# A gated cross-attention decoder: the links of the first feed-forward block redone, its filler dealt out in halves and quarters

### What does this kernel compute?

```python
x = x + tanh(g_xattn[0]) * L0_xattn(layernorm(x), ctx)     # 16 heads of 128, 4 key/value heads, output through Wo
x = x + tanh(g_ffn[0])   * L0_ffn(layernorm(x))
x = x + tanh(g_xattn[1]) * L1_xattn(layernorm(x), ctx)     # 16 heads of 16
x = x + tanh(g_ffn[1])   * L1_ffn(layernorm(x))            # 2 shared and 32 routed experts, 6 per token

def act_quant(x):                       # per token, to 8 bits
    scale = 128 / clip(max(abs(x)), 1e-5)
    return clip(round(x * scale), -128, 127) / scale
def L0_ffn(x, w_gate, w_up, w_down):    # 256 -> 1024 -> 256, weights rounded to -1, 0, 1 times one scale
    inter = silu(act_quant(x) @ w_gate.T) * (act_quant(x) @ w_up.T)
    return act_quant(fwht(inter)) @ w_down.T     # fwht: Walsh-Hadamard transform over 1024, times 1024 ** -0.5
```

### Which lines change?

- `heads_out` takes one key/value group (4 heads) at a time. The 128 partitions of its PSUM bank hold the two halves of the features, 128 columns each, for the sum over all heads; before, they held the sums of heads 0 to 7 and of heads 8 to 15, 256 columns each. Groups 0 and 2 come inside the last `values`, group 1 right behind it, group 3 last. The residual is two independent operations of 128 features.
- The normalised tokens are no longer written before they are quantised: the scale is multiplied by the root once, and one operation quantises. `xn_ready` counts to 3 instead of 4.
- The transposed intermediate lies in two banks, each with its own semaphore step. ACT copies the odd half of each, and DVE's first butterfly reads the even half from PSUM. The factor 1024 ** -0.5 is in the matrix. The first half of the last butterfly releases two of the four products.
- `values1` can be cut in quarters; the filler is placed anew. Its sum is the same. `keys1_low(3)` moves behind the normalised tokens.

```diff
-GATE_BANKS, UP_BANKS, Z_BANKS, ZT_BANKS = (0, 4), (1, 5), (5, 4), (0, 2)
+GATE_BANKS, UP_BANKS, IT_BANKS, Z_BANKS, ZT_BANKS = (0, 4), (1, 5), (2, 0), (5, 4), (0, 2)
...
+        def inter_columns(m):
+
+            return ps[IT_BANKS[m]][:, 0:2 * P].rearrange("p (j a s) -> p j a s", a=2, s=TP)
...
             values1_out(0)
             keys1_high(0)
-            values1_out(1)
             act.wait_ge(xqt_done, 1)
             act.copy(xqT[:, :, :], psb[4][:, 0:KC * TP].rearrange("p (c s) -> p c s", c=KC)).then_inc(xqt_copied, 1)
+            values1_out(1)
             act.wait_ge(deq_ready, 1)
             for m in range(2):
                 act.wait_ge(gu_done, m + 1)
                 act.activation(sg[:, part(m)], ps[GATE_BANKS[m]][:, 0:HF // 2], ACT.Silu, scale=deq[:, 0:1]).then_inc(silu_done, 1)
-            act.wait_ge(it_done, 1)
-            act.mul(iT[:, :, :, :], ps[2][:, :].rearrange("p (j a s) -> p j a s", a=2, s=TP), float(F0) ** -0.5
-                    ).then_inc(it_copied, 1)
-            values1_out(2)
+            for m in range(2):
+                act.wait_ge(it_done, m + 1)
+                act.copy(iT[:, 2 * m:2 * m + 2, 1, :], inter_columns(m)[:, :, 1, :]).then_inc(it_copied, 1)
             keys1_high(1)
             act.preload_act_table(ACT.Exp)
+            values1_out(2)
             keys1_high(2)
             values1_out(3)
...
-                        heads_out(range(HPG))
+                        heads_out(0)
+                        heads_out(2)
                 for r in range(PAIRS - TSETS, PAIRS - 1):
                     product(r)
                 product(PAIRS - 1).then_inc(o_done, 1)
 
-            def heads_out(ns):
-
-                for n in ns:
-                    pe.wait_ge(wo_in[n // HPG], 32)
-                    pe.wait_ge(o_copied, (NH // 2 + n) // HPG + 1)
+            def heads_out(gk):
+
+                t = gk % 2
+                pe.wait_ge(wo_in[t], 32)
+                pe.wait_ge(o_copied, gk + 1)
+                for j in range(HPG):
                     for k in range(2):
-                        hd = n + k * NH // 2
-                        mm = pe.matmul(ps[0][k * TP:(k + 1) * TP, 0:H], oT[:, hd, :], wo[:, 1 - n // HPG, k, n % HPG, :], start=n == 0,
-                                       stop=n == NH // 2 - 1)
+                        mm = pe.matmul(ps[0][k * TP:(k + 1) * TP, 0:P], oT[:, gk * HPG + j, :], wo[:, 1 - t, gk // 2, j, k * P:(k + 1) * P],
+                                       start=gk == 0 and j == 0, stop=gk == NKV - 1 and j == HPG - 1)
                 return mm
...
-            def values1(i, first=0, last=2):
+            def values1(i, first=0, last=2 * KC):
 
                 if i == 0:
                     pe.wait_ge(wl_split, 1)
                 elif first == 0:
                     pe.wait_ge(v1_copied, i)
-                for cc in range(first, last):
+                for quarter in range(first, last):
+                    cc, kc = divmod(quarter, KC)
                     cols = slice(cc * CH, (cc + 1) * CH)
-                    for kc in range(KC):
-                        for m, (t, w) in enumerate(THREE(chi, clo, wl_hi, wl_lo)):
-                            mm = pe.matmul(ps[3][:CH, cc * H:(cc + 1) * H], t[:, i, kc, cols], w[:, kc, H:],
-                                           start=kc == 0 and m == 0, stop=kc == KC - 1 and m == 2)
-                if last == 2:
+                    for m, (t, w) in enumerate(THREE(chi, clo, wl_hi, wl_lo)):
+                        mm = pe.matmul(ps[3][:CH, cc * H:(cc + 1) * H], t[:, i, kc, cols], w[:, kc, H:],
+                                       start=kc == 0 and m == 0, stop=kc == KC - 1 and m == 2)
+                if last == 2 * KC:
                     mm.then_inc(v1_done, 1)
...
-            values1(0, 0, 1)
-            heads_out(range(HPG, NH // 2)).then_inc(wo_done, 1)
-            values1(0, 1, 2)
+            heads_out(1)
+            heads_out(3).then_inc(wo_done, 1)
+            values1(0)
             keys1(0)
-            values1(1)
             keys1(1, 0, 1)
+            values1(1, 0, 2)
             pe.wait_ge(xq_ready, 1)
             for c in range(KC):
                 mm = pe.transpose(psb[4][:, c * TP:(c + 1) * TP], xq[:, c * P:(c + 1) * P], identb[:TP, :TP])
             mm.then_inc(xqt_done, 1)
-            keys1(1, 1, 2)
+            values1(1, 2, 4)
             pe.wait_ge(xqt_copied, 1)
...
-            values1(2, 0, 1)
+            keys1(1, 1, 2)
             for m in range(2):
                 pe.wait_ge(inter_ready, m + 1)
                 for j in (2 * m, 2 * m + 1):
-                    mm = pe.transpose(ps[2][:, j * P:(j + 1) * P], inter[:, j * P:(j + 1) * P], ident[:, :])
-            mm.then_inc(it_done, 1)
-            values1(2, 1, 2)
+                    mm = pe.transpose(ps[IT_BANKS[m]][:, j % 2 * P:(j % 2 + 1) * P], inter[:, j * P:(j + 1) * P], ident[:, :])
+                mm.then_inc(it_done, 1)
+            values1(2)
             keys1(2)
-            values1(3, 0, 1)
-            pe.wait_ge(bt_ready, 1)
-            for j in range(FC // 2):
+            for j in (0, 2, 1, 3):
+                pe.wait_ge(bt_ready, 1 + j % 2)
                 for n in range(2):
                     mm = pe.matmul(ps[Z_BANKS[j // 2]][n * TP:(n + 1) * TP, j % 2 * P:(j % 2 + 1) * P], bT[:, j, n, :], had[:, :],
                                    start=True, stop=True)
                 if j % 2:
                     mm.then_inc(had_done, 1)
-            values1(3, 1, 2)
+            values1(3)
             keys1(3)
-            values1(4, 0, 1)
             for m in range(2):
                 pe.wait_ge(zq_ready, m + 1)
                 for j in range(2):
                     mm = pe.transpose(psb[ZT_BANKS[m]][:, j * P:(j + 1) * P], zq[:, (2 * m + j) * P:(2 * m + j + 1) * P], identb[:, :])
                 mm.then_inc(zt_done, 1)
...
-            values1(4, 1, 2)
+            values1(4, 0, 2)
...
+            values1(4, 2, 4)
             keys1(4)
             values1(5, 0, 1)
 
 
-            columns_of_tokens(3)
-            keys1(5, 0, 1)
+            columns_of_tokens(2)
+            values1(5, 1, 2)
             pe.wait_ge(xt_copied, 2)
             pe.wait_ge(o1w_in, 48)
...
-            values1(5, 1, 2)
+            values1(5, 2, 4)
+            keys1(5, 0, 1)
             pe.wait_ge(ones1_set, 1)
...
             dve.wait_ge(gate_ready, 1)
             dve.wait_ge(wo_done, 1)
-            residual(0, lambda k: gate[k * TP:(k + 1) * TP, 0:1])
+            for k in range(2):
+                half = x[:, k * P:(k + 1) * P]
+                ins = dve.scalar_tensor_tensor(out=half, in0=ps[0][k * TP:(k + 1) * TP, 0:P], scalar=gate[k * TP:(k + 1) * TP, 0:1],
+                                               in1=half, op0=ALU.mult, op1=ALU.add)
+            ch.link(ins)
             xqf = zf[:TP, 0:H]
...
             ch.link(dve.tensor_scalar(amax[:TP, 0:1], amax[:TP, 0:1], rstd[:, 0:1], None, ALU.mult))
-            dve.tensor_scalar(xn[:, :], xqf, rstd[:, 0:1], None, ALU.mult).then_inc(xn_ready, 1)
             act_scales(0, TP, 1.0)
-            dve.wait_ge(xn_ready, 2)
-            ch.link(dve.tensor_scalar(xqf, xn[:, :], ascale[:TP, 0:1], BIG, ALU.mult, ALU.add))
+            ch.link(dve.tensor_scalar(ascale[:TP, 0:1], ascale[:TP, 0:1], rstd[:, 0:1], None, ALU.mult))
+            ch.link(dve.tensor_scalar(xqf, xqf, ascale[:TP, 0:1], BIG, ALU.mult, ALU.add))
             dve.tensor_scalar(xq[:, :], xqf, BIG, 127.0, ALU.subtract, ALU.min).then_inc(xq_ready, 1)
...
-            dve.wait_ge(it_copied, 1)
-            bufs = (iT, bT, iT, bT)
-            steps = ((lambda t: (t[:, :, 0, :], t[:, :, 1, :])),
-                     (lambda t: (t[:, 0:2], t[:, 2:4])),
-                     (lambda t: tuple(t.rearrange("p (i two) a s -> p two i (a s)", two=2)[:, k] for k in range(2))))
-            for n, halves in enumerate(steps):
-                (a0, a1), (b0, b1_) = halves(bufs[n]), halves(bufs[n + 1])
-                dve.tensor_tensor(b0, a0, a1, ALU.add)
-                ins = dve.tensor_tensor(b1_, a0, a1, ALU.subtract)
-                if n < 2:
-                    ch.link(ins)
-                else:
-                    ins.then_inc(bt_ready, 1)
+            for m in range(2):
+                dve.wait_ge(it_copied, m + 1)
+                a0, a1 = inter_columns(m)[:, :, 0, :], iT[:, 2 * m:2 * m + 2, 1, :]
+                dve.tensor_tensor(bT[:, 2 * m:2 * m + 2, 0, :], a0, a1, ALU.add)
+                ins = dve.tensor_tensor(bT[:, 2 * m:2 * m + 2, 1, :], a0, a1, ALU.subtract)
+            ch.link(ins)
+            dve.tensor_tensor(iT[:, 0:2], bT[:, 0:2], bT[:, 2:4], ALU.add)
+            ch.link(dve.tensor_tensor(iT[:, 2:4], bT[:, 0:2], bT[:, 2:4], ALU.subtract))
+            (a0, a1), (b0, b1_) = (tuple(t.rearrange("p (i two) a s -> p two i (a s)", two=2)[:, k] for k in range(2)) for t in (iT, bT))
```

(10 more changed lines are left out.)

### What did one profiled run look like?

One profiled execution on the slowest core, in us unless ns is written; L12 is line 12 of the kernel. 1 busy time (PEld: TensorE's weight loads), 2 busy tenths in 40 slices (PEclk: granted clock), 3 DMA queues, 4 the chain that ended last, 5 costly groups with the idle time before them and its releaser, 6 DMA issues.

```text
span 180.1 us, 3871 instructions; the slowest of 8 cores (178.7 to 180.1 us)
## 1 busy us (share of the span) xinstructions
PE 173.5 (96%) x1569; PEld 136.7 (76%) x1569; DVE 119.9 (67%) x334; ACT 92.1 (51%) x145; POOL 39.9 (22%) x45
## 2 busy tenths in 40 slices
PE   7999999999999999999999999999999999979994
PEld 7688785587867897998979778787888754226993
DVE  0487887699999988759860295965696566965000
ACT  3582665198957695863935145534898402002220
POOL 0007988558830370000400020000000001000000
DMA  5999999500000885999349993068000069950000
GB/s 134 225 300 353 307 345 210 157 2 2 4 0 0 237 229 166 261 278 282 129 139 269 262 347 122 0 165 175 4 4 7 7 148 258 278 211 2 4 0 13
DMA packets 16786, 27.17 MB, mean 151 GB/s; under 512 B 863, under 2 KB 12049, under 8 KB 16386
## 3 DMA queue, kind: packets, MB, share of 16 engines
q1 hardware_dynamic: 16266, 26.59, 51.3%
q10 hardware_dynamic: 504, 0.35, 1.0%
HBM read 26.88 MB, written 0.06 MB: 150 GB/s over the span
## 4 chain that ended last, share of the span: by engine, by line
PE 82%; DMA 7%; SPq 4%; DVE 3%; issue 1%; ACT 1%; POOL 0%
PE psum L714 16%; PE psum L817 10%; PE psum L764 9%; DMA e_w<-in_e_w 7%; PE psum L1100 6%; PE psum L828 6%; PE psum L999 5%; PE psum L895 3%; SPq L386 3%; PE psum L1013 3%; PE psum L909 3%; PE psum L778 3%; PE psum L726 3%; PE psum L696 3%; PE psum L846 2%; PE psum L737 2%
## 5 line engine op out<-in xcount | busy, mean ns | idle before, releaser
L465 POOL TENSOR_TENSOR k_r<-k_var,minus_half 125x4 f32<-125x4 f32 x12 | 14.1, 1175 | 18.9 <-DVE k_var L1201 18.8
L714 PE MATMUL psum<-w_hi,ctx_hi 128*125 128x512 f32 x40 | 16.7, 418 | 0.0
L764 PE MATMUL psum<-kT_hi_lo,qT_hi 128*112 128x500 f32 x48 | 16.5, 402 | 0.2
L1245 DVE CUSTOM_DVE_ANT_0 probs<-psum,mask 112x500 f32<-112x500 f32 x24 | 15.7, 673 | 0.4 <-issue 0.4
L714 PE MATMUL psum<-w_lo,ctx_hi 128*125 128x512 f32 x40 | 15.8, 395 | 0.0
L714 PE MATMUL psum<-w_hi,ctx_lo 128*125 128x512 f32 x40 | 15.7, 394 | 0.0
L817 PE MATMUL psum<-probsT,v 125*128 125x224 f32 x64 | 14.3, 357 | 0.0
L550 ACT ACTIVATE k_sq<-k_tok 125x512 f32<-125x512 f32 x12 | 7.6, 632 | 12.3 <-DVE k_tok L1182 12.3
L582 ACT ACTIVATE probs<-probs,s_neg_max 112x1500 f32<-112x1500 f32 x8 | 12.3, 1545 | 2.3 <-DVE s_neg_max L1250 2.3
L480 POOL TENSOR_SCALAR f_w_raw<-f_w_raw,w_scale 128x2048 f32<-128x2048 f32 x3 | 6.7, 2232 | 30.3 <-DVE w_scale L1175 30.3
L588 ACT COPY probsT<-psum 125x448 f32<-125x448 f32 x13 | 6.6, 531 | 13.2 <-PE psum L828 13.2
(11 more groups left out here) (249 smaller groups left out, 402.2 us busy)
## 6 DMA issues: line engine op xcount, KB each, us to landing
e_w<-in_e_w SPq DMA_DIRECT2D x10, 512.0 KB, 8.4
e_w<-in_e_w SPq DMA_DIRECT2D x6, 768.0 KB, 12.7
wq<-in_L_Wq SPq DMA_DIRECT2D x1, 2048.0 KB, 14.4
wo<-in_L_Wo SPq DMA_DIRECT2D x4, 512.0 KB, 6.3
e_b<-in_e_b SPq DMA_DIRECT2D x2, 748.0 KB, 7.4
e_w<-in_e_w SPq DMA_DIRECT2D x2, 640.0 KB, 11.4
ctx_raw<-in_ctxT SPq DMA_DIRECT2D x5, 250.0 KB, 8.4
w_raw<-in_w_kv SPq DMA_DIRECT2D x4, 256.0 KB, 6.1
```

Source lines behind the costliest of these rows:

```text
L465: pool.tensor_tensor(r, kvar[:, c % SLOTS, :], mhalf[:CH, 0:NKV], ALU.pow).then_inc(kr_ready, 1)
L714: mm = pe.matmul(ps[2 * kv + c % 2][:CH, :], t[:, c // PC, kc, c % PC * CH:(c % PC + 1) * CH], w[:, kc, kv * NKV * HD:(kv + 1) * NKV * HD] ...
L764: mm = pe.matmul(ps[m % 3][:TT, 0:SB], qq[:, 2 * u:2 * u + 2, :].rearrange("p h s -> p (h s)"), kT[:, u // 2, part, n * SB:(n + 1) * SB], ...
L1245: dve.tensor_tensor_reduce(out=probs[:TT, u % 4, n * SB:(n + 1) * SB], in0=ps[m % 3][:TT, 0:SB], in1=mask[:TT, n * SB:(n + 1) * SB], scale ...
```

### How fast was the old version?

| what | value |
|---|---|
| time, median of 3 runs | 182.31 us (182.25 to 182.52) |
| span of the profiled execution, slowest core (core 6) | 180.1 us |
| spans of all cores | 178.7 to 180.1 us |
| granted TensorE clock, every core | 1.000 |
| PE busy | 173.5 us, 96% of the span |
| DVE, ACT, POOL busy | 119.9, 92.1, 39.9 us |
| share of PE in the chain that ended last | 82% |
| share of DMA in that chain | 7% |
| transfers | 27.17 MB, mean 151 GB/s |

### Did it help?

The kernel now needs 1.1% less time.

The changed kernel took 180.70 us (median of 4 runs, 180.48 to 181.18), beside 182.42 us for the kernel before (also 4 runs). The ratio is 0.9887, with a 95% interval of 0.9851 to 0.9923. Timed again beside more runs of the kernel before (182.0 us), it took 180.63 us, a ratio of 0.9902 (0.9873 to 0.9931). Executions over 1.5% longer than the fastest of the same kernel, which had a lowered granted clock on some cores, are left out of all medians and ratios.

What follows compares the result with a forecast made beforehand. PE's queue was taken to nearly bound the kernel where the change acts. The terms 0.35 + 0.2 + 0.5 + 0.45 - 0.15 gave 1.35 us gained, so 180.9 us was predicted, range 180.2 to 181.8.

Steps and rivals of the forecast that it cites:

- output projection ends earlier: End of the output projection: 2.2 us against 2.6 and a small wait, so it ends about 0.35 us earlier.
- small waits behind it go: Behind the projection: residual in two independent halves and one write fewer outrun 4.2 us of filler; PE's small waits go, 0.2 us.
- wait at the butterflies goes: At the butterflies: half-sized copies and steps take PE's 0.5 us wait out of the link.
- query projection starts earlier: Ahead of the query projection: a quarter of values replaces the half key block, ScalarE's copy ends sooner; 0.45 us.
- more filler while the query blocks are made: While query blocks are made: PE takes 0.7 us more filler, a little more than its idle time; 0.15 us given back.
- PE's queue bounds the stretch, and what is gained in it reaches the end: Where the change acts: PE's queue nearly bounds the kernel; gains before the last weight loads, 13.45 us, reach the end.
- The many short products cost 0.6 us more: Output projection: four groups of 128-column products cost 4.36 us against 3.76, 0.6 us more on PE, half inside the attention.
- The rival, in which every group of the projection takes 1.88 us: Output projection: short products don't stream, it costs 3.2 us more than in the sum, time 184.1 us; chance of slower 0.06.
- the small wait beside that filler: Ahead of the projection's last part, kernel before: a small wait counted with 2.6 us, against 2.2 us after the change.
- the link around this norm keeps its length: Around the layer norm between the butterflies and the query projection: the link's length stays the same.

### Why was the prediction right, and where it was not?

The change shortened several links of the feed-forward chain and dealt the filler out anew. The prediction was 180.9 us, from a gain of 1.35 us; 180.7 us was measured, and the part of the gain that the traces place is 1.15 us, from 50.65 to 49.50 us in the stretch on PE from the start of the output projection to the end of the second attention.

**The main cause** is idle time of PE that went, at three places: 0.36 us at the butterflies, where the link became shorter; 0.26 us ahead of the transposes of the third norm, where a quarter block of filler more now stands; and 0.52 us at the first scores, where 0.7 us more of filler now covers the making of the query blocks. With the shorter links and the filler in its old places the stretch took 50.24 us; with the new places and the old quantising and butterflies 49.89 us. So the new places are two thirds of the gain and the shorter links one third. At the first scores PE's step follows the amount of filler behind the query projection, whatever else the kernels differ in: with 0.7, 1.05 and 1.4 us of it, PE took 0.85, 0.50 and 0.33 us from the last pair of high scores to the next block.

The prediction added up how much earlier each stage starts. Counted the same way, its steps compare so with the two traces:

| step | forecast, us | measured, us |
|---|---|---|
| output projection ends earlier | 0.35 | 0.66 |
| small waits behind it go | 0.2 | 0.01 |
| wait at the butterflies goes | 0.5 | 0.36 |
| query projection starts earlier | 0.45 | 0.26 |
| more filler while the query blocks are made | -0.15 | -0.22 |
| not in the sum | | 0.08 |
| sum | 1.35 | 1.15 |

**PE's queue bounds the stretch, and what is gained in it reaches the end: right.** The kernel's time fell at least as much as the stretch. The ratio says 1.4 to 2.7 us, and in a second measurement 1.3 to 2.3 us, a little more than the 1.15 us of the stretch. The mean span of all cores fell by 1.4 us in the second measurement, and with the new projection alone, which left the stretch as it was, by 0.3 us. So some 0.3 us was won outside the stretch, and its cause stays open.

**The many short products cost 0.6 us more: wrong.** 32 records of 128 columns take 1.90 us, the 16 records of 256 columns took 1.88 us. The rival, in which every group of the projection takes 1.88 us, did not come either, as two groups took 1.90 us. The estimate multiplied the 1.09 us of a single piece of 16 records. That figure runs to the modelled end of its last record: from its first start to the start of what follows the piece takes 1.02 us (113.71 to 114.73 us), against 0.95 us for 16 records in the projection. The last 0.07 us may be the change from and to other work, which a run of groups meets once; no run shows it apart. The Trainium skill, page "TensorE: Matmul & The Clock Gate", section "Back-to-back issue gap", gives N / 2.4 + 2.5 ns for the isolated gap at the full clock, an estimate of 56 ns for 128 columns and of 109 ns for 256. The trace, with a granted clock of 0.999 to 1.000, is near it: 1.90 / 32 = 59 ns and 1.88 / 16 = 118 ns a record. The same section has about 81 ns for 128 columns when each product comes with its weight load; here each had a load of 64 columns and took 59 ns, so the measurement decides.

**The projection ends earlier by 0.35 us, and the small waits behind it are worth 0.2 us: the first too small, the second wrong.** It ended 0.66 us earlier, which is the 0.7 us of filler that was taken out ahead of it; the small wait beside that filler, 0.25 us by the prediction's own numbers, was not there. That earlier end is no gain yet, as the filler was then still to be done. With the new projection alone the stretch took 50.61 us, nothing measurable less. The residual and the saved write of the normalised tokens shortened a link that the filler covered anyway: with the old write the transposes of the quantised tokens started at the same time as with the new.

**The wait at the butterflies goes, 0.5 us: right, a little too large.** The links alone gave 0.36 us there. The 0.5 us in the list of waits is a wait of the weight loader, which starts ahead of the products; the product's own row named 0.28 us.

**The query projection starts earlier by 0.45 us: right in kind, too large, and no gain by itself.** Counted from the down product it started 0.26 us earlier. With the half block of keys between the transposes and the query projection again, and the low part of the key block ahead of the normalised tokens, the query projection started 0.33 us later and the stretch took only 0.11 us more, so an earlier start has little worth of its own. What was won in this piece is PE's idle time ahead of the transposes, 0.26 us. The prediction said that the link around this norm keeps its length, which is so, but did not see that PE had too little filler for it.

**More filler behind the query projection gives back 0.15 us: right.** The first product of probabilities had 0.22 us less of a lead than the query projection. This is the 0.7 us of filler that was taken out at the projection, paid here, less the time for which PE had been idle: 0.52 us, where the prediction had 0.55 us. What PE had waited for were the low query blocks, which are made last.

The total was close partly by luck. Without the 0.6 us for dearer products, which did not come, the sum would have been 1.95 us. That error hid 0.8 us of others the other way: 0.3 us at the projection's end, most of it a small wait that did not exist, 0.2 us for the waits behind it, 0.14 us at the butterflies, 0.19 us at the query projection and 0.07 us at the query blocks, less 0.08 us that came outside these steps.

### What carries over to other kernels?

Where one engine's in-order queue is filled with independent work between the links of a chain, count at each link what filler is already done: a link that starts 0.67 us earlier with 0.7 us of filler postponed has won nothing yet. The gain is the idle time that goes, so list the gaps between starts of records on that engine, and move filler from where there is no gap to where there is one; here that gave twice as much as fewer steps in the links. When a piece of filler is moved, look at what it waits for itself: moved next to a delayed low part, a half block cost 0.3 us.

### What did the hardware show that I had not expected?

- Halving the columns of a product halves its record: 59 ns for 128 columns and 118 ns for 256, with a weight load of 64 columns for each and outputs that alternate between the two halves of the partitions. Twice as many products cost nothing.
- One residual operation of VectorE, of 64x256, took 0.48 us and one of 64x128 took 0.35 us: half the columns save only 0.13 us.
- The stretch on PE, some 50 us long, repeats to a few hundredths of a microsecond on most cores (single ones took up to 0.7 us more), while what follows it and contains the last loads varies by up to 1.8 us. The time of the slowest core carries that scatter, so a change of half a microsecond is seen in the stretch and hardly in the time.
